# Fourteen score maxima, the rows of ones and the gate bias change places in the prologue of an attention and expert layer

### Which function is being tuned?

```
mod = (silu(c) @ wmod).reshape(1, 6, 1, 256)
sa, ca, ga, sb, cb, gb = mod[:, 0], ..., mod[:, 5]
ga, gb = (sign(g) * max(abs(g), 0.25) for g in (ga, gb))
h = layernorm(x) * (1 + ca) + sa
q, k, v = split_heads(h @ w_qkv.T + b_qkv)          # 16 heads of 16
attn = softmax(causal(q @ k.T / 4))
x = x + ga * ((attn @ v) @ w_out.T + b_out)
h = layernorm(x) * (1 + cb) + sb
gate = softmax(h @ gate_weight.T)                   # 8 experts, top-1, 320 slots each
x = x + gb * experts(h, gate)                       # gelu(h @ wi) @ wo
```

### What does the change do?

It moves events in the list. The rows of ones (L865) go from the end of the prologue to its middle, behind block 1's parts. Of block 1's 32 maxima 14 go between the later steps of the prologue, 3, 2, 4 and 5 in number. The signs of the gates (`mods_signed`) go from ahead of block 2's projection to ahead of its values. The gate bias goes last, and since bank 0 now serves maxima there, it takes a turn in the ring's bank 7 instead, ahead of block 0's maximum rows.

```
-              ("first_qk", 1), ("mods",), ("values", 1)]
-PROLOGUE_2 = [("turn_x", 2), ("normal", 3), ("mods_signed",), ("first_qk", 2), ("turn_x", 3), ("gate_bias",), ("values", 2),
-              ("first_qk", 3), ("values", 3), ("ones_rows",)]
+              ("first_qk", 1), ("mods",), ("values", 1), ("ones_rows",)]
+PROLOGUE_2 = [("turn_x", 2), ("normal", 3), ("maxima", 3), ("first_qk", 2), ("maxima", 2), ("turn_x", 3), ("mods_signed",),
+              ("values", 2), ("maxima", 4), ("first_qk", 3), ("maxima", 5), ("values", 3), ("gate_bias",)]
...
-    plan += PROLOGUE_2
+    for ev in PROLOGUE_2:
+        if ev[0] == "maxima":
+            for _ in range(ev[1]):
+                emit_max()
+        else:
+            plan.append(ev)
...
-        if ev[0] in ("max_rows", "turn_heads", "scores"):
+        if ev[0] in ("max_rows", "turn_heads", "gate_bias", "scores"):
...
-    read_by_dve = [key[0] == "turn_heads" for key in ring_keys]
+    read_by_dve = [key[0] in ("turn_heads", "gate_bias") for key in ring_keys]
...
-                    dve.wait_ge(gate_bias_done, 1)
-                    dve.tensor_copy(gate_bias[:, :], bank[0][:, 0:E]).then_inc(gate_bias_read, 1)
+                    dve.wait_ge(ring_filled, turn_of[ev] + 1)
+                    dve.tensor_copy(gate_bias[:, :], of_ring(*ev)[:, 0:E]).then_inc(ring_read_v, 1)
...
-                    pe.wait_ge(max_read, units_before[1])
+                    ring_free(turn_of[ev])
                     for k in range(DT):
-                        mm = pe.matmul(bank[0][:, 0:E], product[:, 0, k * P:(k + 1) * P], w_gate_sb[:, k, :],
+                        mm = pe.matmul(of_ring(*ev)[:, 0:E], product[:, 0, k * P:(k + 1) * P], w_gate_sb[:, k, :],
                                        start=(k == 0), stop=(k == DT - 1))
-                    mm.then_inc(gate_bias_done, 1)
+                    mm.then_inc(ring_filled, 1)
...
-                    if u == units_before[1]:
-                        pe.wait_ge(gate_bias_read, 1)
```

More of the change, by code:

```diff
@@ L456, in layer @@
         mods_copied = sem("mods_copied")
-        gate_bias_done = sem("gate_bias_done")
-        gate_bias_read = sem("gate_bias_read")
         dve_chain = sem("dve_chain")
```

### What does the profiler show before the change?

How to read it: one execution, slowest core, us unless ns; L and a number is a source line. 1 busy time by engine, 2 the same in 40 slices (tenths; PEclk the granted TensorE clock), 3 DMA queues, 4 the chain that set the end, 5 groups by cost and what they waited for, 6 DMA issues and landing times.

```text
span 729.4 us, 17162 instructions
## 1 busy us (share of the span) xinstructions
PE 654.1 (90%) x6747; PEld 380.8 (52%) x6747; DVE 542.3 (74%) x1430; ACT 453.8 (62%) x965; POOL 149.6 (21%) x229
## 2 busy tenths in 40 slices
PE   5787898999999999998999999999983399999994
PEld 4654452453334454434444344444532299999994
DVE  6674879788989987998999999853346267777762
ACT  1326454567777758777778877658853166666651
POOL 2000321222103224205233121101034101111212
PEclk9967988899999999999999999999996589999997
DMA  7436327442025133009500060000013744555100
GB/s 260 117 78 160 80 51 164 98 87 45 1 52 124 24 81 74 3 11 254 203 2 3 3 220 14 3 30 30 30 74 142 228 148 148 191 169 171 51 24 19
DMA packets 42131, 66.85 MB, mean 92 GB/s; under 512 B 3822, under 2 KB 31985, under 8 KB 41466
## 3 DMA queue, kind: packets, MB, share of 16 engines
q1 hardware_dynamic: 39746, 59.44, 29.3%
q0 software_dynamic: 2304, 6.31, 2.3%
HBM read 39.36 MB, written 26.78 MB: 91 GB/s over the span
## 4 chain that ended last, share of the span: by engine, by line
PE 74%; ACT 8%; DVE 8%; issue 4%; DMA 2%; POOL 2%; SPq 1%; POOLq 0%; ACTq 0%; DVEq 0%
PE bank L1337 15%; PE bank L1394 14%; PE bank L1426 14%; PE bank L1533 10%; PE bank L1516 8%; PE bank L1280 4%; ACT probs L886 4%; PE bank L1452 2%; PE bank L1499 1%; DVE chunk_max L1138 1%; DVE masked L1144 1%; PE bank L1318 1%; ACT stacks L865 1%; PE bank L1476 1%; PE bank L1309 1%
## 5 line engine op out<-in xcount | busy, mean ns | idle before, releaser
L886 ACT ACTIVATE probs<-bank 128x512 f32<-128x512 f32 (+3 forms) x640 | 293.9, 542 | 79.5 <-PE bank L1426 78.3
L1138 DVE TENSOR_REDUCE chunk_max<-bank 128x1 f32<-128x512 f32 x384 | 250.9, 685 | 27.3 <-PE bank L1394 25.9
L1394 PE MATMUL bank<-stacks 96*32 96x512 bf16 (+6 forms) x1849 | 202.4, 355 | 4.8 <-DVE chunk_max L1144 1.9
L1426 PE MATMUL bank<-stacks 104*32 104x512 bf16 (+5 forms) x1888 | 191.5, 348 | 7.5 <-DVE stacks L1170 4.4
L1337 PE MATMUL bank<-probs,v_sb 128*17 128x512 f32 (+3 forms) x1280 | 147.5, 533 | 2.4 <-POOL probs L772 2.3
L1394 PEld LDWEIGHTS bank<-stacks 96*32 96x32 bf16 (+1 forms) x1849 | 64.0, 95 | 141.2 <-DVE chunk_max L1138 64.6
L1144 DVE CUSTOM_DVE_ANT_0 masked<-bank,causal 128x128 bf16<-128x128 f32 (+3 forms) x256 | 120.5, 484 | 13.8 <-PE bank L1394 12.4
L1426 PEld LDWEIGHTS bank<-stacks 104*32 104x32 bf16 (+1 forms) x1888 | 68.2, 97 | 69.0 <-ACT probs L886 25.8
L772 POOL TENSOR_SCALAR_AFFINE_SELECT probs<-probs 128x512 f32<-128x512 f32 x64 | 40.6, 634 | 291.9 <-ACT probs L886 291.7
L1533 PE MATMUL bank<-w_split,acts 128*128 128x256 f32 x576 | 79.9, 284 | 0.0
L1533 PEld LDWEIGHTS bank<-w_split,acts 128*128 128x128 f32 x576 | 74.4, 190 | 1.5 <-issue 0.8
(11 more groups left out here) (146 smaller groups left out, 527.8 us busy)
## 6 DMA issues: line engine op xcount, KB each, us to landing
stacks<-qk_rows SPq DMA_DIRECT2D x6, 1536.0 KB, 12.7
w_raw<-w_in SPq DMA_DIRECT2D x8, 1024.0 KB, 5.1
w_raw<-w_down SPq DMA_DIRECT2D x8, 1024.0 KB, 8.1
qk_rows<-part SPq DMA_DIRECT2D x32, 192.0 KB, 2.8
slot_rows<-empty SPq DMA_DIRECT2D x1, 5140.0 KB, 30.4
slots_sb<-slot_rows SPq DMA_DIRECT2D x8, 514.0 KB, 4.0
qk_rows<-part SPq DMA_DIRECT2D x32, 128.0 KB, 2.4
stacks<-qk_rows SPq DMA_DIRECT2D x8, 384.0 KB, 4.4
```

Source lines behind the costliest of these rows:

```text
L886: act.activation(probs[:, s % 3, h, 0:width], of_ring(*ev)[:, 0:width], ACT.Exp)\
L1138: dve.tensor_reduce(to, src[:, 0:QB], AX.X, ALU.max).then_inc(max_read, 1)
L1394: mm = pe.matmul(bank[MAX_BANKS[u % 3]][j:j + step, 0:width], stack(g, 0)[0:KR, h, q0 + j:q0 + j + step], stack(g, 1)[0:KR, h, c * QB:c * ...
L1426: mm = pe.matmul(of_ring(*ev)[j:j + step, 0:QB - lo], stack(g, 1)[0:KR + MR, h, kt * P + j:kt * P + j + step], stack(g, 0)[0:KR + MR, h, b ...
```

### What were the times without the change?

| | before |
|---|---|
| median of 3 runs | 731.25 us (730.32 to 732.04) |
| profiled execution: own time, span | 731.17 us, 729.4 us |
| TensorE matmul (PE) busy, mean granted clock | 654.1 us (90%), 0.941 |
| VectorE (DVE) busy | 542.3 us (74%) |
| ScalarE (ACT) busy | 453.8 us (62%) |
| PE busy and clock, 40 to 50 us | 9.13 us, 0.52 |
| PE busy and clock, 60 to 70 us | 4.94 us, 0.66 |
| PE busy and clock, 90 to 100 us | 9.31 us, 0.66 |
| PE busy and clock, 120 to 140 us | 18.00 us, 0.74 |
| PE busy and clock, 140 to 180 us | 38.74 us, 1.00 |
| ScalarE: end of block 1's second part, start of block 2's turned rows | 33.83 us, 44.66 us |
| VectorE reads one maximum of 512 keys (L1138) | 685 ns |
| the same with the mask (L1144), 128 and 256 keys | 286 and 418 ns |

### What did the forecast say?

It took VectorE and ScalarE to bound the kernel until the first scores at 70.0 us, then block 1's maxima, with TensorE 97% busy from 140 us. Half of about 4 us gave 731.25 - 2.25 = 729.0 us, range 724.5 to 734.5.

### Faster or slower?

New time over old: 1.0037, so close to no change.

The changed kernel takes 733.38 us (median of 20 runs, 731.33 to 735.93) where the kernel before takes 731.17 us in the same comparison. The ratio is 1.0037, with a 95% interval of 1.0023 to 1.0050: slower by about 2.2 us. The ratio is estimated from all runs of both kernels and is not the quotient of the two medians. The profiled execution took 735.55 us, with a span of 733.8 us; it is 2.2 us above the median of its kernel, where that of the kernel before lies on its median.

The account below looks back on a forecast made before the run.

Parts of the forecast that it names:

- the rows of ones leave the path: Prologue, before the first scores: 7.66 us of ones on ScalarE no longer delay the copied maximum rows, using ScalarE's idle time.
- the gate signs delay block 2's values: Prologue, VectorE: the signs come ahead of block 2's values, which begin near 58 us instead of 53.8 us.
- some 6 us of new idle time of TensorE there: Prologue, at block 2's values: TensorE has only two banks for values and idles some 6 us.
- the first scores near 76.4 us: End of the prologue: first scores start 6.4 us later than before, with 7.3 us of maxima done.
- a lead at block 2: Ahead of block 2's scores: earlier maxima shorten the burst where TensorE lost about 4 us; half taken, 2.25 us.
- what is won or lost by then should last: From 140 us to the end: TensorE is 97% busy, so the 2.25 us gained earlier should stay.
- The rival in the prediction: Prologue, blocks 0 and 1: TensorE bounds, half of roughly 7 us new idle time stays, 734.5 us; slower had chance 0.30.

### Why was the prediction wrong?

Before a block's scores can start, its maxima have to be read by VectorE, split into two parts, turned into rows by TensorE and copied; a weighing is the product of a block's probabilities with the values.

**The prologue came out nearly as forecast.** The prediction had the rows of ones leave the path, the gate signs delay block 2's values to about 58 us, some 6 us of new idle time of TensorE there, the first scores near 76.4 us instead of 70.0, block 1's scores about where they were, and a lead at block 2. Measured: the ones ran from 33.80 us in ScalarE's gap, the values began at 56.1 us after a wait of 5.11 us, the first scores came at 77.34 us, block 1's at 93.58 instead of 92.54 us, and block 2's at 125.78 instead of 127.29 us. The expected lead was 2.25 us, a little over half of the 4 us that TensorE was said to lose ahead of those scores; it was 1.5 us, and 2.2 us between the means of the three traced kernels with the old prologue and the five with the new one.

**The lead came by a way that the forecast did not have.** Up to block 2's first scores (length; busy time of PE, PEld, DVE, ACT and POOL; granted clock, DMA share, GB/s), before the change and after it:

```profile
0.00:127.29 127.29, 101.58 (x523) 61.45 (x524) 91.89 (x292) 53.61 (x96) 19.67 (x62) 0.86 0.50 130
```

```profile
0.00:125.78 125.78, 96.97 (x524) 61.04 (x524) 92.17 (x292) 53.55 (x96) 19.67 (x62) 0.91 0.47 120
```

TensorE's idle time grew by 3.1 us (25.7 to 28.8) and did not shrink; the matmuls took 4.6 us less, at a clock of 0.91 instead of 0.86. In the other traces it is the same: 24.6 and 26.9 us idle with the old prologue, 27.5 to 28.2 us with the new one, and a clock of 0.86 and 0.88 against 0.91 and 0.92. What raised the clock no run separates. That the size of the lead came out is in part luck.

**The step that failed is the one from block 2 to the end: "what is won or lost by then should last".** It took the list of events behind the prologue as unchanged. It is not: a plan made ahead places projections, scores and maxima by its own estimate of the time, and the 14 maxima set earlier shift that estimate against the rest. Behind block 2's first scores the third head group's four projections of queries and keys came 7 to 8.5 us later (138.8 to 167.0 us instead of 131.8 to 160.0). I had read the profile of the old list as that of the new one. The premise, TensorE 97% busy from 140 us on, was one window of the old list, 140 to 180 us (38.74 of 40 us); to the end it is 92%, and with the new list 36.07 us of those 40.

**The main cause of the measured slowdown is that new list behind block 2's first scores, worth 3.5 to 5 us.** With the changed prologue and the old list from there on, the kernel took 728.41 us, against 733.38 us for the change as made, 5.0 us less; with the old prologue and the new list it took 734.39 us, against 730.92 us for the kernel before. By the ratios to the kernel before, 0.9981 against 1.0037 and 1.0059 against 1, the two differences are 4.1 and 4.3 us; the intervals of the first two (0.9958 to 1.0004 and 1.0023 to 1.0050) do not overlap, and the third (1.0034 to 1.0085) leaves out 1. The stage from those scores to block 4's maximum rows took 54.78 and 54.81 us with the old list, 59.93 and 59.31 us with the new one, whatever the prologue. Of the 5.1 us between the two kernels with the changed prologue, 2.5 us are idle time of TensorE and 2.6 us are longer busy time, at a mean clock of 0.90 instead of 0.96.

**Where it is lost is the end of that stage.** With the old list TensorE has block 2's last scores and a weighing to do while block 3's last maxima are formed into rows, and waits once, 1.01 us. With the new list the scores are done by then, the last projection stands among the last maxima, and TensorE waits 1.88 us for the maximum parts and 1.07 us for the copied rows. Its granted clock, 1.00 before, stands at 0.50 of full speed, the lower of its two levels (1.2 and 2.4 GHz), from 173 to 178 us, and at 1.00 again from 179 us. The Trainium skill, page "TensorE: Matmul & The Clock Gate", section "What's actually happening", says that throttled is the default and that activity releases it; the trace agrees, with 0.50 behind the first of those waits and 1.00 in the same stretch with the old list.

**No single event accounts for it.** The old kernel with only block 2's last scores and a weighing moved ahead of the last maxima took 733.80 us against 731.38 us, which shows that an uncovered end alone costs 2.4 us. But mending one thing in the changed kernel did not clearly help: with the last projection moved behind block 3's first scores it took 734.19 us, and TensorE waited on the last maxima with nothing left to do (four waits of 0.21 to 0.36 us, then 1.06 and 1.07 us). With the last scores held back as cover it took 733.37 us; there ScalarE waited 1.91 us for the stores of the projection before and kept the rows. With GpSimd's subtraction moved off VectorE's copy it took 732.06 us, 1.3 us less, with overlapping intervals. That the new list lacks the cover and also has a late projection load ScalarE, VectorE and GpSimd where the chain of maxima needs them fits these runs, but is not shown; which smallest set of moves would restore the old stage was not tried.

**The rival in the prediction was right in one part and not in its price.** It had the kernel at 734.5 us because TensorE would win back only half of some 7 us of new idle time in the prologue. At the first scores, 7.3 us late, the new idle time was 3.65 us (23.53 against 19.88), and 3.1 us of it were still there at block 2; but the faster matmuls outweighed it, and block 2 came early. The time of 733.38 us came near the rival's for another reason, the new list. A gain from the changed prologue alone is likely but not settled: with the old list behind it the kernel took 728.41 us against 730.92 us, 2.5 us less by the medians and 1.4 us by the ratio of 0.9981, whose interval (0.9958 to 1.0004) just holds 1.

### What carries over to other kernels?

Where a planner orders the work by estimated times, a local move can change the order far behind it (here up to the 402nd of 1656 events, past a stage that starts at the 209th): compare the order of the two kernels past the place of the edit before giving a lead the benefit of lasting. To price a move in such a kernel, join the old order to the new start and the new order to the old start; four times tell the two effects apart. And look at the end of each stage for what covers the chain that starts the next one: four events of scores and a weighing left there were worth 2.4 us, as much as the whole changed prologue gained by the medians (2.5 us, itself not settled).

### What did the hardware show that was not expected?

- A cast of 128x16 elements on VectorE took 1.00 us instead of 0.18 when it began 0.18 us after a subtraction on GpSimd (171.40 us, 1.15 us long), and ended with it; with the subtraction moved, 0.18 us. With the old prologue and the new list it took 1.14 us, from 173.43 us, beside a subtraction of 1.15 us from 173.38 us. The Trainium skill, page "SBUF — State Buffer", section "Who interferes with whom", says that copies and casts of VectorE can take the port pair that it shares with GpSimd and that the later one is then blocked for the whole instruction; the trace agrees, 171.40 + 1.15 = 172.55 against 171.58 + 1.00 = 172.58 us.
- The granted clock fell behind waits of which none was longer than 1.01 us: with the old list and its last scores early, five waits of 2.57 us in all between 170 and 174 us were followed by 0.84 over the next 10.41 us, with 0.50 from 176 to 178 us. With the old list as it was, one wait of 1.01 us in the same place left it at 1.00.
